# B, C and the gate units of a Mamba-2 decoder kernel: which weights are split into high and low parts, in which order, and with plain attention scores

### Which function is being tuned?

```python
h   = rmsnorm(layernorm(x)) * norm_w            # 112 x 1024
proj = h @ in_proj_w.T                          # gate 8192 | hid 8192 | B 1024 | C 1024 | dt 128
hBC = silu(causal_conv4(hid | B | C) + conv_b)
dt  = softplus(dt + dt_bias); A = -exp(A_log)
# per group g of 8 (16 heads of 64 channels share B_g, C_g):
M   = (C_g @ B_g.T) * exp(segsum(A * dt))       # 112 x 112 per head
y   = M @ (hid * dt) + Dp * hid
y   = group_rmsnorm(y * silu(gate)) * gnorm_w
x1  = x + layernorm(x) + y @ out_proj_w.T       # residual stream
q   = layernorm(x1)
x2  = x1 + softmax(q @ ctx.T) @ ctx             # ctx 375 x 1024
z   = layernorm(x2)
r   = softmax(z @ gate_w.T)                     # 8 experts
out = x2 + ((z * (r @ in_scale)) @ sign(weight).T) * (r @ out_scale) + bias
```

### What was edited?

Six things are done together.

- B and C are split in groups 1 to 7 (in group 0 they stay whole). Their product has tokens on the partitions, 256 columns wide, in all groups; it is evicted and turned by two transposes like the hid channels.
- The last gate unit of groups 2 to 7 becomes "mixed": its first two k-tiles are multiplied plainly, the other two are split. Only half the unit goes through ScalarE and VectorE.
- The call lists of TensorE, ScalarE and VectorE are reordered in every group.
- The attention scores are plain products of the uncentred stream x1; the mean is taken out afterwards with the sums of the context rows, which ScalarE accumulates. The query is no longer centred ahead of the transposes, and neither it nor the context is split. The transposes of x1 start while the last output products still run.
- The context by rows is loaded ahead of the context by columns. 3 filler products instead of 6 stand before the softmax, none where 14 stood; the sum of the router weights moves behind the scores.
- The router's scale products contract over 128 rows (120 of them zero) instead of 8.

```diff
-    return set(range(WHOLE_FIRST)) | {unit_of(g, 0) for g in range(G)} | {unit_of(g, FIRST_OUT - 1) for g in range(2)}
+    return set(range(WHOLE_FIRST)) | {unit_of(g, FIRST_OUT - 1) for g in range(2)}
+def mixed_units():
+    return {unit_of(g, FIRST_OUT - 1) for g in range(2, G)}
...
+                if u in mixed:
+                    mid = len(k_tiles) // 2
+                    pe.wait_ge(w_in[u % RAW], 16 * (u // RAW + 1))
+                    for j in range(mid):
+                        pe.matmul(proj[c % 2][0:S, 0:width], h_all[:, k_tiles[j], :], raw_slot(u)[:, j * width:(j + 1) * width],
+                                  start=(first and j == 0), stop=False)
+                    pe.wait_ge(lo_done, splits(u))
+                    split_products(proj[c % 2][0:S, 0:width], u, lambda j: slice((mid + j) * width, (mid + j + 1) * width),
+                                   (h_hi, h_lo), k_tiles[mid:], False, last).then_inc(unit_done, 1)
+                    return
...
                 elif i == 0:
-                    project_turned(g)
+                    free_proj(g, 0)
+                    project(u, 1 + 5 * g, 2 * P, range(KD))
...
             def turn_pre(g, e):
-                src = pre[e - 1]
+                src = pre[(3 * g + e) % 2]
                 turn(t_pre, lambda t: src[:, t * P:(t + 1) * P], hi - lo, S, S).then_inc(pre_turned, 1)
...
             for g in range(3, G - 1):        # TensorE's list
                 seg(g - 1, 2)
+                turn_pre(g, 0)
                 slot(g, 2)
                 slot(g, 3)
+                seg(g - 1, 3)
                 y_product(g - 1, 0)
-                seg(g - 1, 3)
                 slot(g, 4)
+                y_product(g - 1, 1)
                 turn_pre(g, 1)
-                y_product(g - 1, 1)
+                cb(g)
...
-            sum_gate()
-            keep_warm(y_ps, WARM_LN1)
-            for n, (lo, hi) in enumerate(PIECES):
-                pe.wait_ge(tail_ln, 5 + lo // TPH)
-                turn(q_banks[n], lambda t: y[:, (lo + t) * P:(lo + t + 1) * P], hi - lo, S, S).then_inc(q_turned, 1)
-            for n, (lo, hi) in enumerate(CTX_PARTS):
-                pe.wait_ge(ctx_hi_done, n + 1)
-                pe.wait_ge(ctx_lo_done, n + 1)
-                ...
-                    for m, (l, w) in enumerate([(y_hi, w_hi), (y_lo, w_hi), (y_hi, w_lo)]):
-                        mm = pe.matmul(proj[0][0:S, 0:LKE], l[:, k, :], ctx_part(w, n)[:, k - lo, :], ...)
+            turn_x1(1)
+            pe.wait_ge(ctx_summed, CK)
+            ...
+            for k in range(KD):
+                ...
+                mm = pe.matmul(proj[0][0:S, 0:LKE], stream_t[:, k, :], ctx_cols[:, k, :], start=(k == 0), stop=(k == KD - 1))
+                if k == 1:
+                    turn_x1(2)
+            mm.then_inc(sc_mm, 1)
+            sum_gate()
             keep_warm(seg_ps, WARM_SOFTMAX)
...
-                    mm = pe.matmul(piece(is_banks, n)[:, t - lo, :], scales[0][:, t * P:(t + 1) * P], route_t, ...)
+                    mm = pe.matmul(piece(is_banks, n)[:, t - lo, :], tall_scales[0][:, t * P:(t + 1) * P], tall_route, ...)
...
                 else:                        # ScalarE's split; VectorE's has the same n
-                    nc.scalar.copy(hi_of(u)[:], raw_slot(u)).then_inc(hi_done, 1)
+                    n = UNIT // 2 if u in mixed else 0
+                    nc.scalar.copy(hi_of(u)[:, n:], raw_slot(u)[:, n:]).then_inc(hi_done, 1)
...
             y_gate(G - 1, 0)                 # VectorE's list, end of the last group
-            decay_cb(G - 1, 3)
             add_out(0)
+            add_out(1)
+            y_add(G - 1, 1)
             y_low(G - 1, 0)
-            y_add(G - 1, 1)
             y_gate(G - 1, 1)
             slot(G - 1, 11)
             slot(G - 1, 12)
             y_low(G - 1, 1)
             slot(G, 9)
-            add_out(1)
-            ctx_low(0)
-            centre(base, 0, LAST_PARTS, add_last)
...
+            ts(prob, ctx_sum_rows, minus_mean_1, None, ALU.mult).then_inc(mx_done, 1)
+            v.wait_ge(mx_done, 1)
             v.wait_ge(sc_mm, 1)
-            nc.vector.tensor_reduce(small[:, 12:13], proj[0][0:S, 0:LK], AX.X, ALU.max).then_inc(mx_done, 1)
+            tt(prob, prob, proj[0][0:S, 0:LK], ALU.add).then_inc(mx_done, 1)
+            v.wait_ge(mx_done, 2)
+            nc.vector.tensor_reduce(small[:, 12:13], prob, AX.X, ALU.max).then_inc(mx_done, 1)
```

More of the change, by code:

```diff
@@ L86, in build @@
     is_out = out_units()
-    whole = whole_units()
+    whole, mixed = whole_units(), mixed_units()
     split_units = [u for u in range(N_MIX) if u not in whole]
@@ L188, in build @@
         c0 = N_MIX % RAW
[L189 to L192 removed]
+        ctx_cols = raw[:, (c0 + 2) * UNIT:(c0 + 2) * UNIT + KD * LKE].rearrange("p (k n) -> p k n", k=KD)
+        ctx_rows = raw[0:LC, c0 * UNIT:c0 * UNIT + CK * D].rearrange("p (c d) -> p c d", c=CK)
+        tall_scales = [raw[:, (c0 + 2 * n + 2) * UNIT - D:(c0 + 2 * n + 2) * UNIT] for n in range(2)]
+        scales = [b[0:NE, :] for b in tall_scales]
         def ffn_slot(f):
@@ L219, in free_raw @@
         def free_raw(engine, v):
-            if v in whole:
+            if v in whole or v in mixed:
                 engine.wait_ge(unit_done, v + 1)
@@ L379, in _ @@
             group_scale(G - 1)
+            nc.gpsimd.memset(tall_route, 0.0).then_inc(route_cleared, 1)
             pool.wait_ge(y_added, 2 * G)
             pool.dma_start(bias[:], bias_d).then_inc(bias_in, 16)
-            for n, col, count in ((2, 2, 4), (3, 4, 11)):
+            for n, col, count in ((2, 2, 4), (3, 4, 10)):
                 pool.wait_ge(tail_ln, count)
@@ L460, in project_out @@
                         mm.then_inc(x1_out, 1)
+                    if last and n == 1 and bank is last_banks[1]:
+                        turn_x1(0)
                 if not last:
                     mm.then_inc(unit_done, 1)
[L464 to L476, removed]
             def free_proj(g, n):
@@ L597, in _ @@
             slot(0, 6)
+            slot(0, 7)
+            back(0, 0)
             turn_pre(0, 2)
-            slot(0, 7)
+            slot(0, 8)
+            slot(1, 0)
             seg(0, 0)
-            slot(0, 8)
-            back(0, 0)
-            slot(1, 0)
             slot(1, 1)
             seg(0, 1)
+            back(0, 1)
+            seg(0, 2)
             slot(1, 2)
-            seg(0, 2)
-            back(0, 1)
+            turn_pre(1, 0)
+            y_product(0, 0)
             slot(1, 3)
             seg(0, 3)
-            y_product(0, 0)
             slot(1, 4)
             turn_pre(1, 1)
+            y_product(0, 1)
+            cb(1)
             slot(1, 5)
-            y_product(0, 1)
             slot(1, 6)
+            seg(1, 0)
             slot(1, 7)
+            turn_y(0, 0)
             turn_pre(1, 2)
-            seg(1, 0)
-            turn_y(0, 0)
-            cb(1)
             slot(1, 8)
@@ L626, in _ @@
             back(1, 0)
-            seg(1, 1)
             slot(1, 11)
             slot(1, 12)
+            slot(2, 0)
+            slot(2, 1)
+            seg(1, 1)
+            turn_pre(2, 0)
             back(1, 1)
-            slot(2, 0)
+            slot(2, 2)
             seg(1, 2)
-            slot(2, 1)
-            slot(2, 2)
+            y_product(1, 0)
             seg(1, 3)
-            y_product(1, 0)
             slot(2, 3)
+            slot(2, 4)
             y_product(1, 1)
             turn_pre(2, 1)
-            slot(2, 4)
             slot(2, 5)
@@ L647, in _ @@
             turn_y(1, 1)
+            slot(2, 9)
+            back(2, 0)
             turn_pre(2, 2)
-            slot(2, 9)
             slot(2, 10)
-            back(2, 0)
             slot(2, 11)
@@ L673, in _ @@
                 slot(g, 8)
+                turn_y(g - 1, 1)
+                slot(g, 9)
                 turn_pre(g, 2)
-                slot(g, 9)
-                turn_y(g - 1, 1)
+                back(g, 0)
                 slot(g, 10)
-                back(g, 0)
                 slot(g, 11)
@@ L683, in _ @@
             slot(G - 1, 0)
+            back(G - 2, 1)
             seg(G - 2, 1)
-            back(G - 2, 1)
             slot(G - 1, 1)
+            turn_pre(G - 1, 0)
             seg(G - 2, 2)
+            slot(G - 1, 2)
+            seg(G - 2, 3)
             y_product(G - 2, 0)
-            seg(G - 2, 3)
-            slot(G - 1, 2)
             slot(G - 1, 3)
-            turn_pre(G - 1, 1)
             cb(G - 1)
             y_product(G - 2, 1)
+            turn_pre(G - 1, 1)
             slot(G - 1, 4)
@@ L723, in out_scales @@
             def out_scales(h):
-                pe.matmul(proj[h][0:S, :], route_t, half(scales[1], h), start=True, stop=True).then_inc(os_mm, 1)
+                pe.matmul(proj[h][0:S, :], tall_route, half(tall_scales[1], h), start=True, stop=True).then_inc(os_mm, 1)
             def sum_gate():
@@ L919, in gate_silu @@
```

(167 more changed lines are left out.)

238 lines of the change are left out of this document (124 added, 114 removed).

### What does the profiler show before the change?

One profiled execution on the slowest core, in us unless ns is written; L12 is line 12 of the kernel. 1 busy time (PEld: TensorE's weight loads), 2 busy tenths in 40 slices (PEclk: granted clock), 3 DMA queues, 4 the chain that ended last, 5 costly groups with the idle time before them and its releaser, 6 DMA issues.

```text
span 412.1 us, 6611 instructions; the slowest of 8 cores (408.1 to 412.1 us)
## 1 busy us (share of the span) xinstructions
PE 393.0 (95%) x2403; PEld 307.9 (75%) x2403; DVE 353.8 (86%) x532; ACT 327.4 (79%) x422; POOL 62.2 (15%) x77
## 2 busy tenths in 40 slices
PE   3968899999999999999999999999999999999996
PEld 3836577768777877787777877787778777898774
DVE  3448979899999999999999999999999999996452
ACT  1439498999998879997899879987998999862711
POOL 2021008005200122011201111111113101121000
PEclk9998999999999999999999999999999999999969
DMA  7999999999999999997999899989998999586001
GB/s 134 330 340 338 332 339 347 329 340 335 336 341 343 336 326 331 347 333 256 310 348 351 289 311 341 344 285 294 339 340 313 292 340 363 148 214 241 13 0 45
DMA packets 18114, 119.86 MB, mean 291 GB/s; under 512 B 2549, under 2 KB 3279, under 8 KB 4005
## 3 DMA queue, kind: packets, MB, share of 16 engines
q1 hardware_dynamic: 17218, 118.37, 86.4%
q0 software_dynamic: 864, 1.07, 1.1%
HBM read 118.80 MB, written 0.63 MB: 290 GB/s over the span
## 4 chain that ended last, share of the span: by engine, by line
PE 85%; DMA 5%; DVE 3%; SPq 2%; issue 2%; ACT 2%; DVEq 0%
PE proj L413 38%; PE acc L456 19%; PE t_pre L474 6%; DMA raw<-in_w 5%; PE y_ps L554 4%; PE acc L818 2%; PE t_mix L529 2%; PE proj L424 2%; PE seg_ps L540 2%; PE proj L456 2%; PE t_pre L394 2%; PE y_ps L394 1%; PE proj L762 1%; SPq L296 1%; SPq L291 1%
## 5 line engine op out<-in xcount | busy, mean ns | idle before, releaser
L1204 DVE TENSOR_TENSOR w_lo<-raw,w_hi 128x2048 fp32r<-128x2048 f32 x60 | 136.1, 2303 | 10.6 <-ACT w_hi L853 10.6
L853 ACT CAST w_hi<-raw 128x2048 fp32r<-128x2048 f32 x60 | 113.6, 1916 | 11.9 <-DMA raw<-in_w 11.9
L413 PE MATMUL proj<-w_hi,h_hi 128*112 128x512 f32 x240 | 100.0, 417 | 4.7 <-DVE w_lo L1204 4.7
L413 PE MATMUL proj<-w_lo,h_hi 128*112 128x512 f32 x240 | 95.0, 396 | 0.0
L413 PE MATMUL proj<-w_hi,h_lo 128*112 128x512 f32 x240 | 94.9, 395 | 0.0
L1200 DVE SCALAR_TENSOR_TENSOR w_lo<-raw,gnw,w_hi 128x1024 fp32r<-128x1024 f32 x64 | 78.2, 1279 | 0.7 <-ACT w_hi L847 0.7
L847 ACT ACTIVATE w_hi<-raw,gnw 128x1024 fp32r<-128x1024 f32 x64 | 69.8, 1146 | 0.0
L1310 DVE SCALAR_TENSOR_TENSOR conv<-t_pre,par,conv 128x111 f32<-128x111 f32 (+2 forms) x240 | 59.6, 325 | 2.3 <-ACT conv L888 2.2
L374 POOL TENSOR_TENSOR skip<-hid,rows 112x512 f32<-112x512 f32 x16 | 32.7, 2043 | 185.7 <-ACT hid L902 185.7
L413 PEld LDWEIGHTS proj<-w_hi,h_hi 128*112 128x112 f32 x240 | 42.1, 175 | 18.3 <-issue 5.7
L413 PEld LDWEIGHTS proj<-w_lo,h_hi 128*112 128x112 f32 x240 | 42.1, 176 | 14.0
(11 more groups left out here) (212 smaller groups left out, 503.4 us busy)
## 6 DMA issues: line engine op xcount, KB each, us to landing
raw<-in_w SPq DMA_DIRECT2D x108, 1024.0 KB, 15.5
raw<-in_ctx_t SPq DMA_DIRECT2D x1, 1504.0 KB, 9.8
raw<-in_ctx_n SPq DMA_DIRECT2D x1, 1500.0 KB
raw<-in_w SPq DMA_DIRECT2D x1, 512.0 KB, 8.2
decay<-in_x SPq DMA_DIRECT2D x2, 224.0 KB, 4.2
hid<-in_ffn_bias POOLq DMA_DIRECT2D x1, 448.0 KB, 10.1
out_x<-base SPq DMA_DIRECT2D x1, 224.0 KB, 2.4
out_x<-base SPq DMA_DIRECT2D x2, 112.0 KB, 2.0
```

The lines of the kernel that those rows point to most:

```text
L413: mm = pe.matmul(dst, l[:, k, :], w(u)[:, cols(j)], start=first and j == 0 and n == 0, stop=last and j == len(k_tiles) - 1 and n == 2)
L853: nc.scalar.copy(hi_of(u)[:], raw_slot(u)).then_inc(hi_done, 1)
L1204: tt(lo_of(u)[:], raw_slot(u), hi_of(u)[:].bitcast(F32), ALU.subtract).then_inc(lo_done, 1)
```

### How fast was the old version?

| | |
|---|---|
| median of 3 runs | 413.76 us (413.22 to 434.07) |
| profiled execution, its own time | 413.91 us |
| its span, slowest core (5) | 412.1 us; all cores 408.1 to 412.1 |
| PE busy | 393.0 us (95%), 2403 matmuls |
| DVE busy | 353.8 us (86%) |
| ACT busy | 327.4 us (79%) |
| DMA | 119.86 MB, mean 291 GB/s |

### What was expected?

TensorE was taken to bound the groups, busy in all 42.80 us of a middle group, with VectorE close behind. Sum: 413.8 - 2.1 (groups) + 1 (last group) - 3.3 (scores) - 0.5 (clock) = 408.9 us, between 404.5 and 413.0.

### Faster or slower?

Run time went down by 0.67%.

The change makes the kernel faster, by less than forecast: the ratio to the kernel before is 0.9933, 95% interval 0.9907 to 0.9960, which is 2.8 us of 413.6. (The ratio and the figure of 410.9 us leave out the runs in which a die's clock was lowered; the plain median of four runs, 417.17 us, holds two of those.) The profiled execution took 410.41 us against 413.91, its slowest core 408.6 us against 412.1.

A forecast was written before the change was run, and what follows sets the result against it.

The forecast's parts named there:

- The scores: Tail, last output product to exponential: plain scores 5.1 us, transposes 0.6, VectorE work about 1.7, 7.4 for 10.7; 3.3 us less.
- The scale products: Router's scale products in the tail: as many columns over 128 rows, may lift the 0.50 clock behind them; 0.5 us less.
- The groups: Groups on TensorE: B and C split save 4.1 us in seven groups, mixed units cost 2.0 in six; about 2.1 less.
- The fear that VectorE would be full: Middle groups: 1.15 us more splitting brings VectorE to 41.9 us against TensorE's 42.5, expected to give back some gain.
- The case against: VectorE at 98% makes TensorE wait about 1 us in six groups, 2 more at the end: 415 us; no chance given.
- The last group: Last group's end: VectorE already sets the pace, so its extra 1.15 us of splitting goes onto the end; 1 us added.

### Why the prediction came out, and which of its steps did not

The prediction was 408.9 us in a range of 404.5 to 413.0; measured were 410.9 by the ratio. It forecast 4.9 us less and the change brought 2.8. The sum was right in its largest term and wrong in what it left out. That the total came so near is in part luck: by the slowest core before and after, the signed product gained 2.8 us more than was counted, while the start, the attention product and groups 1 to 6 gave 4.0 us less (1.3, 1.7 and 1.0).

**The main cause.** The gain comes from the tail, and the new groups give a part of it back. With the tail of the change alone, behind the old groups, the ratio to the kernel before was 0.9887, 4.7 us less; with the new groups as well it is 0.9933, 2.8 us less. In the tail two parts do it: the plain scores, and the router's scale products contracted over 128 rows, 120 of them zero. The second alone gave 2.5 us (ratio 0.9939), which leaves 2.2 us for the plain scores together with the fewer filler products; no run has the plain scores alone.

**The scores: right.** Counted were 5.1 us for 16 plain passes of 376 columns, 0.6 of transposes and 1.7 of mean correction, maximum and scale, 7.4 in place of 10.7. The traces have 5.08 us for the passes and 7.48 for the whole path, 3.23 less on the slowest cores.

**The scale products: the term that was mis-sized.** The step said that contracting over 128 rows instead of 8 takes as many columns and may lift the clock behind, worth 0.5 us. The columns are as many, but the clock is the second half of the gain: the long products alone in the kernel before gave 2.5 us, and taking them out of the full change cost 2.2 us (ratio 0.9986 instead of 0.9933). The row that showed the chance was read rightly, the signed product at a clock of 0.50; its price was at hand too: its first 16 matmuls took 5.4 us there and 3.0 on the cores whose clock held. The time is that of the slowest of eight cores, and 5 of 8 fell there, so a fall must be priced nearly whole, not by a chance. The slowest core lost 3.27 us to it with all the matmuls around; the kernel got 2.5 of them back, since a core that had kept its clock there, but started group 1 late, ended at 411.0 us, 1.1 us ahead of the slowest.

**The groups: half of what was summed.** By the sum, B and C gain 0.6 us in seven groups and the mixed units lose 0.33 in six, 2.1 us together. Unit for unit that is what the chain shows: 2.83 and 0.19 us for B and C with their transposes where the turned form took 3.56, 3.12 for a mixed unit where a split one took 2.78, and a middle group of 42.59 us where it was 42.80. Groups 1 to 6, for which the sum gives 1.95 us, gain only 0.96: some 0.8 in the four middle ones, and 0.15 in the first two together (0.46 less in group 1, 0.31 more in group 2). In those two TensorE stands 0.29 us and takes over a product of group 0 of 0.19; the rest isn't accounted for. The fear that VectorE would be full came true by its number (42.04 us busy of 42.59, forecast were 41.9 of 42.5) but not by its effect: TensorE is busy in all 42.59 us. (The case against, waits of 1 us in six groups and 2 more at the end, was given as 415 us; its own terms add up to 416.9.)

**The last group: the right size, the wrong cause.** The prediction added 1 us for VectorE's longer list, from a row in which the chain of waits left TensorE for VectorE. In that row TensorE was busy for 4.50 of 5.00 us: VectorE ended the chain but TensorE hardly waited. The stretch did grow by 0.94 us. TensorE now stands 1.33 us instead of 0.5 around the first of the last output products. The new order puts the y product ahead of the turn of y, and two additions, one of output sums and one of y, ahead of y's low part. With only that order put back these waits came to 0.8 us or less on all cores, with VectorE's splits as long as in the change, and on the two slowed chips where this ran, kernels with the new order kept 1.3 us on all 16 cores; so they hang on the order. What that is worth in time stays open, as those runs fell on chips with a low clock.

**What the sum left out.** Two terms, both of the clock. In group 0 the new lists leave TensorE waiting for a split unit, and on 10 of 24 cores the clock was under 0.90 between 40 and 45 us; these cores began group 1 at 54.4 us or later, the others at 53.3 or earlier. The fall alone costs 1.5 us: from the end of the wait to group 1 the cores took 14.2 us with it and 12.65 without. The slowest core of the profiled execution reached group 1 1.29 us later than before, so without the fall it would have lost nothing there. And with 3 filler products (whose result nobody reads) instead of 6 ahead of the softmax, and none where 14 stood ahead of the scores, the clock fell to 0.50 in the attention product on 2 of 8 cores, 1.68 us on the slowest; with 6 again it fell on none of 8, which one trace makes likely and doesn't prove. The prediction put the removed fillers at nothing and gave no reason. In the kernel before the clock was 1.00 there on all 8 cores, so no row showed the fall, but that the change took work from TensorE just ahead of a wait stood in its own list.

By the Trainium skill, TensorE: Matmul & The Clock Gate, Part 1, the clock is set by how busy the engine has been recently. The trace agrees for group 0: TensorE stood for 2.13 us, and the products behind it ran at 0.43 us each instead of 0.23, which is the clock of 1.2 GHz; but another core of that run waited 2.15 us and kept its clock. For the signed product the rule doesn't settle the matter by itself: in the scale products ahead of it TensorE was busy 2.58 of 2.58 us with 8 rows and the clock still fell.

### What carries over to other kernels?

Where a kernel's time is that of the slowest of eight cores, look at the granted clock of all eight, not of one: a fall that hits any core can be paid nearly whole (3.27 us on the core, 2.5 in the time). Thin products ahead of a long one (8 rows out of 128) can be filled up with rows of zeros at no cost of their own on TensorE (0.70 us against 0.69), and here that kept the clock up; taking out filler products or plain work ahead of a wait can lose it again. When the chain of waits leaves TensorE, read how busy TensorE is in that stretch before charging it anything: 4.50 of 5.00 us busy means half a microsecond, not five.

### What did the runs show of the hardware?

- The clock went with the rows in use where the busy time was the same. The 16 scale matmuls have the same columns with 8 rows as with 128 and, where the clock is high, take the same time (4 of them 0.69 and 0.70 us); with 8 rows the clock fell to 0.50 (1.2 GHz) in or behind them on 5 of 8 cores, with 120 rows of zeros added on none of 8. By the Trainium skill, TensorE: Matmul & The Clock Gate, Why this matters for your kernels, a product with 32 rows takes as long as one with 128; the traces show the same for 8 rows.
- A plain product of 512 columns costs 0.86 us, in two passes of 0.43 (3.44 us for four), a split one 0.70 in three (2.78 for four); turned, with 112 columns moving for each 128 x 128 weights, B and C took 3.56 us, and as 256 columns in three fast products 2.83.
- In the last three sets of runs the cores ran at lower clocks: in their profiles the mean over a core was 0.85 to 0.96, where it was 0.98 to 1.00 in the first two sets. The kernel before took 439.9, 451.4 and 437.4 us there, and 413.6 and 413.8 us in the first two. In many stretches the mean clock was 0.81. The Trainium skill, TensorE: Matmul & The Clock Gate, Part 1, gives a clock of 13/16 for a die whose peak-current limiter acts. The number agrees; that it was the limiter is shown by no run here.
